# Top-2 experts on 64 packed tiles of token rows instead of 71 padded ones

### What is the reference?

```python
NUM_EXPERTS, TOP_K = 8, 2
xf = x.reshape(-1, 128)                               # 4096 tokens, normalised
weights, indices = jax.lax.top_k(xf @ gate_w.T, 2)
weights = jax.nn.softmax(weights, axis=-1)
combine = zeros((4096, 8)).at[arange(4096)[:, None], indices].add(weights)
for e in range(8):
    h = jax.nn.silu(xf @ w1[e].T) * (xf @ w3[e].T)    # 128 -> 384
    out = out + combine[:, e:e + 1] * (h @ w2[e].T)   # 384 -> 128
x = t + out
```

### What does the change do?

The rows are no longer padded. 8192 pairs fill exactly 64 tiles (SLOTS_D). Where the border between two experts lies inside a tile, that tile is run for both, so there are 64 + 7 = 71 items of a tile and an expert: item t takes tile t - expert(t). What each item gives is multiplied by a mask (`owned`, 1 where the row is that expert's) and added to its tile in `y_ring`, 16 result tiles.

- POOL: 64 gathers instead of 71, `rows_d` has 8 places instead of 6, and 16 gathers are issued ahead of the first scatter. 64 scatters instead of 71, from `y_ring`; scatter(t) waits until item t + 7 has been added (`e_acc`), since only then is tile t complete for certain, and from t = 6 on for an older scatter too. Earlier, it sets `y_ring` to zero once.
- DVE: behind product(t + 2) comes `add_owned(t)`: one scalar_tensor_tensor of 128x128 that masks and adds, its place found by registers. From item 16 to item 64 it also zeroes a place whose scatter has landed. Ahead of that it reads the item map into registers, behind product 1. The padded starts go (seven instructions), four small ones come in for the first item of each expert, and six for the mask.
- PE: the transposed rows now stay in a ring of 16 tiles, and `up` finds its tile by registers, which it reads from the item map first. Transposes end at tile 63.
- ACT: `evac_y` waits for `e_acc` of five items earlier, not for a scatter's landing.
- The one-hot lists are for 64 tiles instead of 72; `results` has no spare rows; a table of 256 columns goes from the constants.

```diff
+SLOTS_D = PAIRS // P
+TILES_D = SLOTS_D + EXPERTS_D
 RUN_D = TILES_D - 1
-ROWS_D = 6
+ROWS_D = 8
+RING_D = 16
+BEHIND_D = EXPERTS_D - 1
-GATHERS_AHEAD = 9
...
+        y_ring = extra[:, 0:RING_D, :]
+        yx_d, _ = shared(scratch, 0, [P, OUT_D + RING_D, P])
-        yx_d, at = shared(arena, at, [P, OUT_D, 2, P])
...
             pool.wait_ge(d_tab, 16 * BLOCKS)
+            pool.wait_ge(d_tr, BLOCKS)
+            nc.gpsimd.memset(y_ring, 0.0).then_inc(s_zero, 1)
             pool.wait_ge(d_idx, 1)
...
             def scatter(t):
-                pool.wait_ge(e_y, t + 1)
+                pool.wait_ge(e_acc, t + BEHIND_D + 1)
+                if t >= OUT_D:
+                    pool.wait_ge(e_st[t % OUT_D], 16 * (t // OUT_D))
                 nc.gpsimd.indirect_dma_start(
                     out=results[:, :],
                     out_offset=bass.IndirectOffsetOnAxis(ap=dest_i[:, t:t + 1], axis=0),
-                    in_=yx_d[:, t % OUT_D, 0, :], in_offset=None).then_inc(e_st[t % OUT_D], 16)
+                    in_=y_ring[:, t % RING_D, :], in_offset=None).then_inc(e_st[t % OUT_D], 16)
...
-            link(nc.vector.tensor_scalar(tiles_i[:], n_run[:, :, TILES - 1], float(P - 1), None, ALU.add))
-            link(nc.vector.tensor_scalar(tiles_i[:], tiles_i[:], 7, None, ALU.arith_shift_right))
-            link(nc.vector.tensor_copy(tiles_f[:], tiles_i[:]))
-            link(nc.vector.tensor_tensor_scan(end_tile[:], zeros[:, 0:EXPERTS_D], tiles_f[:], 0.0, ALU.add, ALU.add))
-            link(nc.vector.tensor_tensor(base[:], end_tile[:], tiles_f[:], ALU.subtract))
-            link(nc.vector.tensor_scalar(base[:], base[:], float(P), -1.0, ALU.mult, ALU.add))
-            link(nc.vector.tensor_tensor(n_run[:], n_run[:], base[:].unsqueeze(2).to_broadcast([P, EXPERTS_D, TILES]),
-                                         ALU.add))
...
+            def add_owned(t):
+                if RING_D <= t <= SLOTS_D:
+                    old = t - RING_D
+                    dve.wait_ge(e_st[old % OUT_D], 16 * (old // OUT_D + 1))
+                    link(nc.vector.memset(y_ring[:, t % RING_D, :], 0.0))
+                dve.wait_ge(e_y, t + 1)
+                if t > 0:
+                    dve.wait_ge(e_acc, t)
+                y = y_ring[:, bass.ds(slot_of_item(t), 1), :]
+                nc.vector.scalar_tensor_tensor(y, yx_d[:, t % OUT_D:t % OUT_D + 1, :], owned[:, t:t + 1], y, ALU.mult,
+                                               ALU.add).then_inc(e_acc, 1)
+
+            product(0)
+            product(1)
+            expert_of = tile_experts(mybir.EngineType.DVE)
...
             for t in range(RUN_D):
-                product(t)
+                if t + 2 < RUN_D:
+                    product(t + 2)
+                add_owned(t)
...
             def up(t):
                 b = t % 3
-                x_t = yx_d[:, (t - X_AHEAD) % OUT_D, 1, :]
+                x_at = OUT_D + ((t - expert_of(t)) & (RING_D - 1))
+                x_t = yx_d[:, bass.ds(x_at, 1), :].rearrange("p o c -> p (o c)")
...
             for t in range(RUN_D):
                 if t + 2 < RUN_D:
                     up(t + 2)
-                if t + X_AHEAD < RUN_D:
+                if t + X_AHEAD < SLOTS_D:
                     rows_t(t + X_AHEAD)
                 down(t)
```

More of the change, by code:

```diff
@@ L390, in metaformer @@
         b_w = [sem(f"b_w{i}") for i in range(2)]
-        b_gath = [sem(f"b_gath{i}") for i in range(4)]
+        rows_in = [sem(f"rows_in{i}") for i in range(ROWS_D)]
+        b_gath = rows_in[:4]
         b_sc = [sem(f"b_sc{i}") for i in range(2)]
```

118 lines of the change are left out of this document (70 added, 48 removed).

### Where does the old version spend its time?

How to read it: one execution, slowest core, us unless ns; L and a number is a source line. 1 busy time by engine, 2 the same in 40 slices (tenths; PEclk the granted TensorE clock), 3 DMA queues, 4 the chain that set the end, 5 groups by cost and what they waited for, 6 DMA issues and landing times.

```text
span 681.3 us, 13862 instructions
## 1 busy us (share of the span) xinstructions
PE 476.7 (70%) x4937; PEld 370.8 (54%) x4937; DVE 380.3 (56%) x1045; ACT 372.2 (55%) x789; POOL 341.5 (50%) x352
## 2 busy tenths in 40 slices
PE   4999511136557655168999998835899888988854
PEld 1345500012335444036787787415799888888854
DVE  4396688898221113379999999988122122221246
ACT  1478466528121212128777876420788777777733
POOL 3000000000678787266888888200777777777740
PEclk9899555559687778558999999965799999999987
DMA  8011469200264653610000000345111111111229
GB/s 282 2 33 49 103 193 317 102 0 0 58 152 105 151 109 31 197 62 2 2 4 2 3 3 3 112 91 170 55 52 55 51 52 55 51 52 52 55 69 337
DMA packets 40770, 55.77 MB, mean 82 GB/s; under 512 B 10464, under 2 KB 31008, under 8 KB 40320
## 3 DMA queue, kind: packets, MB, share of 16 engines
q1 hardware_dynamic: 29584, 40.64, 18.7%
q0 software_dynamic: 10688, 14.04, 9.6%
q10 hardware_dynamic: 432, 0.23, 0.1%
HBM read 34.99 MB, written 19.89 MB: 81 GB/s over the span
## 4 chain that ended last, share of the span: by engine, by line
POOL 32%; PE 22%; issue 16%; DVE 14%; ACT 8%; DMA 7%; SPq 0%; DVEq 0%; POOLq 0%; ACTq 0%
POOL arena L597 7%; POOL results L604 7%; POOL arena L577 6%; PE psum L1472 5%; PE psum L1444 4%; ACT arena_b L1270 3%; POOL v_x L567 2%; POOL scratch L523 2%; PE psum L1758 2%; PE psum L1764 2%; PE psum L1774 2%; POOL x_tok L560 2%; POOL x_tok L584 2%; ACT arena_b L1268 2%; POOL y_odd L532 2%
## 5 line engine op out<-in xcount | busy, mean ns | idle before, releaser
L523 POOL DMA_INDIRECT scratch<-table,idx x32 | 31.4, 980 | 174.8 <-DVE idx L868 165.4
L1157 DVE TENSOR_TENSOR arena<-arena,psum 128x384 f32<-128x384 f32 x71 | 39.3, 554 | 139.6 <-PE psum L1764 139.6
L597 POOL DMA_INDIRECT arena<-normed,gather_i x71 | 68.7, 967 | 62.1 <-DVE gather_i L1133 40.7
L604 POOL DMA_INDIRECT results<-arena,dest_i x71 | 70.1, 988 | 24.3 <-issue 19.2
L577 POOL TENSOR_TENSOR arena<-arena,peak 128x1024 f32<-128x1024 f32 x32 | 60.9, 1903 | 25.4 <-DVE peak L980 25.4
L1444 PE MATMUL psum<-cst,arena 128*128 128x128 f32 x327 | 56.5, 286 | 24.0 <-DMA arena<-normed,gather_i 21.0
L1389 ACT COPY arena_b<-w_sb 128x768 f32 x71 | 58.5, 825 | 22.8 <-issue 21.7
L1758 PE MATMUL psum<-arena,arena_b 128*128 128x128 f32 x426 | 60.5, 279 | 0.0
L1764 PE MATMUL psum<-arena,arena_b 128*128 128x128 f32 x426 | 60.1, 278 | 0.0
L1774 PE MATMUL psum<-arena 128*128 128x128 f32 x426 | 59.1, 276 | 0.0
L1299 ACT ACTIVATE arena_b<-psum,bu_sb 128x512 f32<-128x512 f32 (+1 forms) x24 | 16.5, 686 | 77.8 <-PE psum L1587 77.8
(11 more groups left out here) (263 smaller groups left out, 1125.9 us busy)
## 6 DMA issues: line engine op xcount, KB each, us to landing
arena<-in_w_down_dram SPq DMA_DIRECT2D x8, 768.0 KB, 4.6
w_sb<-in_w_dram SPq DMA_DIRECT2D x3, 1536.0 KB, 11.6
table<-extra SPq DMA_DIRECT2D x8, 256.0 KB, 2.3
y_even<-x_tok SPq DMA_DIRECT2D x16, 128.0 KB
y_odd<-zeros SPq DMA_DIRECT2D x4, 512.0 KB
normed<-extra SPq DMA_DIRECT2D x8, 256.0 KB, 2.3
x_image<-x_tok SPq DMA_DIRECT2D x16, 128.0 KB
x_tok<-x_image SPq DMA_DIRECT2D x1, 2048.0 KB, 8.8
```

The costliest lines, as they stand in the source:

```text
L523: nc.gpsimd.indirect_dma_start(out=rows_b[:, e // 4 % 4, e % 4, :], out_offset=None, in_=table[:, :], in_offset=bass.IndirectOffsetOnAxis( ...
L597: nc.gpsimd.indirect_dma_start(out=rows_d[:, t % ROWS_D, :], out_offset=None, in_=normed[:, :], in_offset=bass.IndirectOffsetOnAxis(ap=gat ...
L604: nc.gpsimd.indirect_dma_start(out=results[:, :], out_offset=bass.IndirectOffsetOnAxis(ap=dest_i[:, t:t + 1], axis=0), in_=yx_d[:, t % OUT ...
L1157: nc.vector.tensor_tensor(act_d[:, b, :], silu_d[:, b, :], psum[:, 4 + b, 0:FF_D], ALU.mult).then_inc(e_act, 1)
```

### What were the times without the change?

| | us |
|---|---|
| median of 3 runs | 684.9 (683.19 to 686.45) |
| the profiled execution | 683.09 |
| its span, first to last instruction | 681.3 |
| attention ends, building the lists begins, about | 428 |
| first gather of the stage | 475.11 |
| last product of the loop ends | 656.7 |
| first load of the results | 661.03 |

### What did the forecast say?

Limits: PE first, POOL's instruction count in the middle, PE behind the last gather. 2.1 us ahead of the first gather plus 3.15 at the last scatters gave 5.3: 684.9 to 679.6 us, 8-in-10 range 676.5 to 688.5.

### Faster or slower?

The edit saved 0.61% of the run time.

The changed kernel takes **679.5 us**, median of 16 runs (675.7 to 683.1), against 684.9 us for the kernel before, median of 16 (680.2 to 686.5). The ratio is estimated at 0.9939 (the quotient of the medians, 0.992, lies inside the interval), 95% interval 0.9917 to 0.9960: a small gain, larger than its uncertainty. A few executions of these kernels, before and after alike, run in a slower state, near 760 us, and all medians and ratios here leave them out. The profiled execution took 677.05 us, its span is 675.2, so again 1.8 us lie around the span.

What follows compares the result with a forecast made beforehand.

Steps and rivals of the forecast that it cites:

- three stretches with three limits: Top-2 expert stage: PE sets the pace first, POOL's instruction count in the middle, PE's work behind the last gather at the end.
- Ahead of the first gather: Before the expert loop: fewer DVE instructions and narrower one-hot products bring the first gather 2.1 us earlier (2.0 to 2.6).
- The loop's head: Start of the expert loop: map reads on PE and DVE stay hidden; the first scatter moves later, idling POOL some 9 us.
- DVE's reading: Loop's head, behind product 1: DVE reads the map in 3.3 us at no cost; 0.6 us lost if it needed 5.
- The first scatter: Loop's head: scatter(0) waits for item 7 to be added, so starts at 505.5 instead of 490.02, DVE's leg being 0.65 us.
- The middle: POOL's alternating gathers and scatters: 46 steps of 2.57 us, no longer wait, last gather at 624.9, 18 us earlier.
- The tail: Behind the last gather: 216 passes on PE take 24.1 us, PE ends at 652.9, last scatter 3.15 us earlier.
- A bubble on PE: Rival: registers ahead of each up() delay PE, 2.6 us giving 682.2 or 8.6 giving 688.2; chance 0.16.
- DVE in POOL's way: Rival: DVE's additions block POOL's indirect DMAs, up to 0.29 us each, 13.6 us in all, 692.9; chance 0.12.
- The 1.02 us: Against DVE blocking POOL: the first gather before took 1.02 against 0.97 us beside such DVE instructions, at most 0.05 each.
- The ring: Rival: in the loop's middle, hand-overs and landings exceed 10.3 us for four steps; 1 us over costs 11.5, 691; chance 0.07.
- POOL's count everywhere: Rival: POOL's instruction count decides throughout, 14 instructions of 1.285 us fewer, 20.1 us gained, 664.8; chance 0.05.

Runs made afterwards that it cites:

- e2: The changed kernel with 14 gathers instead of 16 ahead of the first scatter, same distance in the loop: 722.4 us, ratio 1.054 to the kernel before.
- the fixed places: The changed kernel with `up` taking its tile at a fixed place and PE reading no map (results not the layer's): 677.7 us, ratio 0.989 to the kernel before.

### Why was the prediction right, and where it wasn't?

The time of 679.6 us was met by the median of 679.5. That it is so close is luck: in the trace the terms miss by up to 1.8 us and in part cancel. The mechanism was right: three stretches with three limits, a head in which POOL idles, steps of 2.57, and a tail in which PE works off 216 passes. By the traces the change gives 3.6 us and not 5.3; the rest of the difference of medians is inside the scatter of the runs. One sum is off by 0.3 (679.6 + 13.6 is 693.2, not 692.9), which changes nothing.

**Ahead of the first gather.** DVE's removals gave 1.68 us ahead of slot_f and some 0.4 behind it, as forecast (2.1). Two terms were too small. I took nothing for eight columns fewer in PE's products, though my own upper bound was 0.5; it was 0.45, so these products go nearly by their columns. And POOL's start came 0.54 us earlier, which I had no term for. 3.1 us instead of 2.1.

**The loop's head: this step failed.** "On PE it ends within half a microsecond of the landing of the first gather, and the first product waits for the fourth gather: hidden." The reading took until 5.2 us behind the first gather (with the load out of the way), where undisturbed rows are there after 2.5. The gather had also been moved into a 2 MB load that I never looked at, since the diff doesn't touch it. Of the 2.0 us given back before the first product these two account for 1.5, the lengthened fourth gather for 0.2 and the registers ahead of the first product for 0.3; I had put both of these at nothing. The first product was so at 26.8 where a full 2.1 us off would be 25.8, and half of that 1.0 reaches down(0). The larger part is a term that I didn't have at all: the clock's rise stayed where it was, at 32.4 (32.5 before), so that even an undisturbed lead of 2.1 us would have been worth 1.05 at down(0). 0.5 and 1.05 are the +1.6 of the table. DVE's reading cost nothing, as forecast.

**The first scatter.** Seven items of 2.12 held to 0.01 us (485.38 to 500.21). From down(7) to the scatter it was 2.47, forecast 2.25: the addition is 0.35 and not 0.29, and 0.53 pass between the copy's end and it, for signal and registers together. POOL idled 10.5 us, forecast 8 to 10.

**The middle** held: 46 steps of 2.567, no wait closed round POOL. Two gathers fewer in the head would have closed it, so the margin was real but narrow: e2's run puts the point where it begins to cost between 14 and 16.

**The tail.** 24.7 us of PE for 24.5 forecast. "The last transpose is at 624.9 + 3.54" was wrong by 1.02 us on the good side: I took the landing of a padding gather for that of a real one. It hid part of the loss of the head. Behind PE's end the leg over DVE was 0.72 (2.64 against 1.92), forecast 0.65. The final stretch from the first load to the end was 0.45 longer, which is inside what it varies by between executions (19.6 to 21.0 us).

**The rivals.** A bubble on PE: none at each item, shown by the fixed places, 0.3 us once. DVE in POOL's way: it happens, but only to a transfer that starts while an instruction with two SBUF inputs runs; 0.05 us in the kernel after's middle. The 1.02 us that the prediction held against it couldn't tell, since the instruction it names (475.76) started when the gather was already running. The ring: not at 16, but shown at 14. POOL's count everywhere: no, but it is nearest to what is worth doing next. The prediction named the idle stretch of POOL as a loss and did not ask whether more gathers would fit into it. With six more, and the load later, the kernel is 2.4% faster than the kernel before, instead of 0.6%.

### What carries over to other kernels?

When a queue alternates two kinds of work and idles before the second kind may begin, each item of the first kind that is moved into the idle time saves a whole step behind it, not one instruction, until the idle time is used up. A stage that is made to start earlier starts into whatever was running then: look for loads of other stages in that window, even where the edit doesn't touch them, and expect several holds in parallel, of which removing one shows little. Compare the moment at which the clock rises before giving an edit credit for an earlier stage: what is won ahead of it counts half, and it moves by itself. Where two engines can block each other, look at the single instructions and at which of them started first; a mean hides it. And take the duration of a transfer from one of the same kind of data; padding isn't.

### What did the runs show of the hardware?

- A gather whose 128 indices name one row lands after 3.5 us, one of 128 different rows after 2.5.
- The first gather, started 1.8 to 2.6 us after a 2 MB load was issued (DMA share 0.92 to 1.03 in the windows), landed 5.5 to 6.3 us after its start in seven traces, and 2.5 to 2.7 us in the four with the load moved.
- A gather or scatter that POOL started while DVE ran an instruction with two SBUF inputs took up to 0.39 us longer (1.34 and 1.38 us); one started during an instruction with one input in PSUM did not.
- POOL's first gather started 0.47 us after the instruction that releases it instead of 1.01 when another POOL instruction stood between two waits ahead of it.
- Four register instructions and an ISA ahead of every six products cost PE nothing while it is busy (2.12 us an item with and without) and 0.3 us once, ahead of the first product.
- The moment at which PE's clock rose lay 2.5 to 5.6 us behind the first product in fourteen traces, at landmarks 28.9 to 32.5.
- Executions of the same code differed by up to 8 us before the touched stage was reached, with granted clocks of 0.90 against 0.81 in one 50 us stretch. Landmarks relative to an instruction just ahead of the change compare what spans can't.
